# Two transformer layers on one core: the third batch's routing is moved beside the last value products, the fourth's by three tiles, and the first expert tiles are started beside the output product

## The chip, the core and the metric

The kernel runs on one core of a Trainium2 chip. The core has a matrix engine (TensorE, "PE" in the profile, with "PEld" for its weight loads), a vector engine (VectorE, "DVE"), an engine for pointwise functions (ScalarE, "ACT"), a general engine (GpSimd, "POOL") and a queue engine that issues most transfers (SyncE, "SP"). Each engine carries out its own list of instructions in the order in which the program lists them, and waits at semaphores for the others. The metric is the time of one execution in microseconds (us), measured on the device; lower is better.

## The reference, cut to what matters

Four sequences ("batches" 0 to 3) of 512 tokens, 128 wide, go through two layers, each an attention and a feed-forward part with a residual sum around it:

```python
x = x + attention0(layernorm(x))       # 16 heads of width 8, causal
x = x + experts(layernorm(x))          # 8 experts, two chosen for each token
x = x + attention1(layernorm(x))       # one shared key and value head, rotary
x = x + fp4_ffn(layernorm(x))
```

The experts part projects the normalised tokens, finds from the hyperbolic distance to 8 centroids the two nearest experts and their weights (the *routing*), and adds for each token the two experts' outputs `gelu(x @ W1 + b1) @ W2 + b2` with these weights. The change concerns the end of `attention0` and the beginning of the experts.

## The kernel before

**Steps.** A program function, `network_order`, writes out one list of steps by hand; each engine goes through this one list and issues its own part of every step. So the place of a step in the list is its place on every engine that it uses, and `merged(one, two)` spreads the steps of two lists evenly over each other (the step with index i of n stands at (i + 0.5)/n; in a tie the first list goes first).

**Attention 0.** For each batch b and group g of four heads: `S` (scores for the row maxima: PE lines 589 and 592, DVE line 828), `MP` and `MT` (the maxima are split on DVE and turned on PE, line 640), `ST` 0 to 9 (ten units of transposed scores: PE lines 613 and 616, then an exponential on ACT, line 715), `PV` (the value product: 32 matmuls, line 632, copied by ACT, line 756), `OT` (turned, line 670, and normalised on DVE, lines 847 and 848). `ST` has two PSUM banks, so a unit waits for the exponential of the one before the last. Each `PV` waits for all ten exponentials of its group and stands two units into the next group. After a batch's four groups come `ONT` (turned, line 676; ACT copy, line 761) and `WO` (the output product, line 682; DVE adds it to `x`, line 856). In the list, `steps0[3]` is batch 3's `S` beside batch 2's `ST`, `steps0[4]` (called `steps0[B]`, 55 steps) is batch 3's `ST`, and `steps0[5]` is `PV`, `OT`, `ONT`, `WO` of batch 3 alone.

**Routing.** Each batch goes through 16 steps: `LN` (DVE statistics, lines 1135 and 1138; a power on POOL, lines 1151 and 1152), `NORM` (DVE, line 1145), `XT` (four transposes on PE, line 1181; ACT copy, line 1263), `XH` (projection on PE, line 1186; ACT, line 1270), `SQ` (POOL, line 1462), `DOT` (16 small products on PE, lines 1192 and 1193; DVE copy, line 1298), `R0`, `R1`, `RA`, `RB`, `R2`, `R3`, `R4` (some 36 small DVE operations, lines 1412 to 1454, with a power on POOL behind `R0`, line 1465, and behind `R3`, line 1468), `CNT` (DVE, line 1305), `RANK` (PE, lines 1201 to 1204; DVE, lines 1308 and 1309) and `POS` (DVE, lines 1355 to 1389; the long form, lines 1361 to 1389, for batches 1 and 3). Then eight `SCAT` on POOL (line 1479) scatter the batch's rows, with an indirect transfer each, to their places in DRAM.

**Tiles.** The rows of batches 0 and 1 make 23 tiles of 128 rows, those of batches 2 and 3 another 23. A round r of `experts_order` holds the load of a tile some rounds ahead (`XG`, issued by SP, line 1168), its transpose `XTT` r (PE, line 1217; DVE splits it in two, lines 1317 and 1318), `H` r-1 (four products, lines 1230 to 1233, and a Gelu on ACT, line 1275), `HT` r-2 (line 1239; ACT, line 1280) and `Y` r-3 (lines 1251 and 1253). `with_round[r]` is what else follows in the list behind that round: before, the routing of batches 2 (rounds 0 to 8) and 3 (rounds 0 to 13).

**One PSUM bank for many.** `MT`, `XT`, `XH`, `DOT`, `RANK`, `OT`, `ONT` and `WO` all write the bank `misc`, and `take` makes each of them wait until the step that had it before it has been read:

```python
            def take(s, value):
                if free[0]:
                    pe.wait_ge(*free[0])
                free[0] = (s, value)
```

The waits that the change meets are these: `XT` on PE waits for its `NORM`; `WO` gives `misc` back when DVE has added it to `x` (`take(a["xdone"], b + 1)`); an `XTT` waits for the DVE split of the tile before it; the first load waits for the scatters; and the late weights (`LOADX`) stood ahead of it in SP's queue, with `LOADF`:

```python
            if name == "XT":
                pe.wait_ge(N["norm"], B + b + 1)
                take(M["xnT"], b + 1)
            elif name == "XTT":
                pe.wait_ge(ld_xg[n % XG], 16 * (n // XG + 1))
                if n:
                    pe.wait_ge(M["xsplit"], n)
                else:
                    pe.wait_ge(A[0]["oTs"], B * G)
```

Of the kernel before, what the change touches and what calls it, by code (L numbers as in the profile page):

```python
# [39 lines left out]
B, T, D = 4, 512, 128  # L40
# [13 lines left out]
XG, YB = 4, 3  # L54
# [95 lines left out]
def routing_order(b):  # L150

    return [(n, b, 0, 0) for n in ROUTING]


def pairs(name, b, n, tile=0):

    return (name, b, n, tile)


def experts_order():  # L160


    rounds = []
    last = HALVES * NTL
    for k in range(-2, last + 1):
        o = []
        if k == -2:
            o += [("XG", n, 0, 0) for n in range(XG)]
        if k + 2 < last:
            o += [("REG", k + 2, 0, 0), ("XTT", k + 2, 0, 0)]  # L170
        if 0 <= k + 1 < last:
            o.append(("H", k + 1, 0, 0))
        if 0 <= k < last:
            o.append(("HT", k, 0, 0))
        if k >= 1:
            o.append(("Y", k - 1, 0, 0))

        n = k + 2 + XG
        late = [NTL + 2 * (n - NTL - 2), NTL + 2 * (n - NTL - 2) + 1] if NTL + 2 <= n < NTL + 4 else []
        if n < last and not NTL <= n < NTL + XG:  # L180
            late = [n]
        o += [("XG", m, 0, 0) for m in late]
        rounds.append(o)
    return rounds
# [44 lines left out]
def merged(one, two):  # L229

    at = [((i + 0.5) / len(one), 0, i) for i in range(len(one))] + [((i + 0.5) / len(two), 1, i) for i in range(len(two))]
    return [(one, two)[w][i] for _, w, i in sorted(at)]


def network_order():

    def of(stage, steps):
        return [(stage, *step) for step in steps]

    def upto(steps, mark):  # L240
        at = steps.index(mark)
        return steps[:at], steps[at:]

    def setup(*names):
        return [("SETUP", n, 0, 0, 0) for n in names]
# [3 lines left out]
    o = of("A0", first0[:1]) + setup("QKCOLS") + of("A0", first0[1:2]) + setup("CLEAR")  # L249
# [3 lines left out]
    def flat(lists):  # L253
        return [step for r in lists for step in r]


    route = [of("M", routing_order(b)) for b in range(B)]
    scatter, gather = ([[("M", *pairs(n, b, m)) for m in range(2 * NB)] for b in range(B)] for n in ("SCAT", "GATH"))
# [3 lines left out]
    o += merged(first, zeros[:NTL]) + rest[:1]  # L262
    last, rest3 = upto(of("A0", steps0[3]), ("A0", "S", 3, 3, 0))
    o += merged(merged(rest[1:] + last, route[0]), merged(weights, zeros[NTL:]))
    o += merged(rest3, route[1][:3] + scatter[0][:2])
    late = 5 * len(steps0[B]) // 8
    o += merged(of("A0", steps0[B][:late]), merged(route[1][3:], scatter[0][2:]))
    o += merged(of("A0", steps0[B][late:]) + of("A0", steps0[B + 1]), route[2][:2] + scatter[1]) + setup("LOADX", "LOADF")

    rounds = [of("M", r) for r in experts_order()]  # L270
    quant = [[("SETUP", n, c, 0, 0)] for c in range(3) for n in ("QW", "QV", "TW")]


    with_round = {r: [] for r in range(len(rounds))}

    def put(r, *steps):
        with_round[r] += of("M", steps)

    for r, names in enumerate((("XT",), ("XH", "SQ"), ("DOT",), ("R0",), ("R1", "RA", "RB"), ("R2", "R3"), ("R4",), ("CNT", "RANK"), ("POS",))):
        put(r, *((n, 2, 0, 0) for n in names))  # L280
    for r, names in ((0, ("LN",)), (1, ("NORM",)), (3, ("XT",)), (4, ("XH", "SQ")), (6, ("DOT",)), (7, ("R0",)), (9, ("R1", "RA", "RB")),
                     (10, ("R2", "R3")), (11, ("R4", "CNT")), (12, ("RANK",)), (13, ("POS",))):
        put(r, *((n, 3, 0, 0) for n in names))
    for m in range(2 * NB):
        put(9 + m * 5 // 8, pairs("SCAT", 2, m, 9 + m * 5 // 8))
        put(14 + m * 3 // 4, pairs("SCAT", 3, m, 14 + m * 3 // 4))
    for m, step in enumerate(quant):
        with_round[16 + 2 * m] += step
    at = NTL + 3
# [7 lines left out]
        put(at + r, ("COMB", 1, t, 0))  # L297
    for r, n in ((12, "LN"), (13, "NORM")):
        with_round[at + r] += of("A1", [(n, 1, 0, 0)])
    o += flat(rounds[r] + with_round[r] for r in range(at + 14))  # L300

    early = steps1[0].index(("S", 0, 2, 0))
    moved = [("LN", 2, 0, 0), ("NORM", 2, 0, 0)]
# [19 lines left out]
def network(nc, z, wqkv, wout, cent, wp, bp, w1, b1, w2, b2, wq, bq, wk, bk, wv, bv, wo, bo,  # L323
            wg, wu, wd, rope_q, rope_k, pick, out):
    ctx = ExitStack()
    with ctx:
# [1328 lines left out]


        order = network_order()
        block = ctx.enter_context(nc.Block())

# [154 lines left out]
```

## Time and profile before

| | us |
|---|---|
| median of 3 runs | 691.24 (690.13 to 691.47) |
| the profiled execution, its own time | 690.41 |
| its span in the trace | 688.6 |

The span is what the engines' records cover; the execution's own time is 1.81 us longer. In the profile a line of the timeline gives the start, the duration, the engine, the line of the kernel, the operation with its output and inputs, how many of them were merged into it, and in brackets how long the engine had been idle before it and what ended that. `PEclk` is the clock that TensorE was granted, as a share of 2.4 GHz.

### The profile page before, as it was taken

The numbers are of one execution on the slowest core, as the hardware profiler recorded it, in microseconds if no ns is written. First come the engines' busy times: TensorE is split into PE (matmuls) and PEld (weight loads), VectorE is DVE, ScalarE is ACT, GpSimd is POOL, SyncE is SP. The second block draws the span as 40 slices with busy tenths as digits, with TensorE's granted clock in tenths as the row PEclk, the third lists the DMA queues.
The fourth block names the chain that finished last, engine by engine and source line by source line (L and its number), as shares of the span: only waits on it lengthen the run. The fifth ranks groups of instructions, "written<-read, shape, count | busy, mean of one in ns | idle before, by whom it ended". The sixth has DMA issues, their size and how long they took to land.

```text
span 688.6 us, 12898 instructions
## 1 busy us (share of the span) xinstructions
PE 576.2 (84%) x4502; PEld 388.3 (56%) x4502; DVE 466.5 (68%) x1155; ACT 339.0 (49%) x654; POOL 222.6 (32%) x224
## 2 busy tenths in 40 slices
PE   3586999999888859989988799488998999897775
PEld 1343566565644438778966566245645666445544
DVE  4689687859984625765556567857876878565981
ACT  2021667666666624435535142346656666764221
POOL 6511010222234322360454025622021102234784
PEclk9999999999999989999999899979999999999987
DMA  8527787866321131121224004203103110000001
GB/s 259 139 64 170 171 226 151 165 147 119 75 60 42 40 105 35 52 78 58 82 70 112 14 27 124 61 25 95 26 25 96 42 34 27 14 14 1 15 17 30
DMA packets 51295, 53.43 MB, mean 78 GB/s; under 512 B 6976, under 2 KB 44082, under 8 KB 51202
## 3 DMA queue, kind: packets, MB, share of 16 engines
q1 hardware_dynamic: 49185, 48.42, 27.8%
q0 software_dynamic: 2048, 4.20, 2.2%
q8 instruction: 38, 0.62, 0.4%
q14 instruction: 24, 0.19, 0.1%
HBM read 33.56 MB, written 21.10 MB: 79 GB/s over the span
## 4 chain that ended last, share of the span: by engine, by line
PE 37%; DVE 15%; POOL 5%; issue 4%; ACT 3%; DMA 1%; SPq 1%; POOLq 0%; DVEq 0%; ACTq 0%
PE ps L632 5%; PE ps L1251 4%; DVE mx L828 4%; PE ps L613 4%; PE ps L589 4%; PE ps L1535 2%; PE ps L658 2%; PE ps L1239 2%; PE ps L592 1%; ACT pT L715 1%; PE ps L1230 1%; DVE xn L1145 1%; PE ps L616 1%; DVE x L1326 1%; PE ps L1232 1%
## 5 line engine op out<-in xcount | busy, mean ns | idle before, releaser
L828 DVE TENSOR_REDUCE mx<-ps 128x2 f32<-128x1024 f32 (+2 forms) x192 | 195.8, 1040 | 64.8 <-PE ps L592 63.9
L715 ACT ACTIVATE pT<-ps 128x512 f32<-128x512 f32 x320 | 182.9, 596 | 53.1 <-PE ps L616 49.7
L592 PE MATMUL ps<-mask_qk,identb 128*128 128x128 bf16 (+2 forms) x352 | 87.2, 248 | 0.0
L616 PE MATMUL ps<-mask_kq,identb 128*128 128x128 bf16 (+1 forms) x320 | 81.4, 254 | 0.0
L632 PE MATMUL ps<-pT,vA 128*32 128x512 f32 (+3 forms) x1024 | 77.0, 435 | 1.4 <-ACT pT L715 1.4
L613 PE MATMUL ps<-stB,kA 128*128 128x512 bf16 (+3 forms) x256 | 61.5, 306 | 11.3 <-ACT pT L715 10.7
L613 PE MATMUL ps<-stB 128*128 128x512 bf16 (+3 forms) x256 | 61.2, 304 | 5.7 <-ACT pT L715 4.4
L589 PE MATMUL ps<-kA,stA 128*128 128x512 bf16 (+3 forms) x256 | 57.6, 307 | 9.4 <-DVE mx L828 8.4
L589 PE MATMUL ps<-stA 128*128 128x512 bf16 (+3 forms) x256 | 57.6, 306 | 8.1 <-DVE mx L828 4.6
L632 PEld LDWEIGHTS ps<-pT,vA 128*32 128x32 f32 x1024 | 40.1, 109 | 31.3 <-issue 20.1
L1275 ACT ACTIVATE pT<-ps 128x512 f32<-128x512 f32 x46 | 27.4, 596 | 61.5 <-PE ps L1233 61.4
L1251 PE MATMUL ps<-w_sb,pT 128*128 x368 | 49.8, 279 | 0.8 <-ACT pT L1285 0.8
L1251 PEld LDWEIGHTS ps<-w_sb,pT 128*128 128x128 f32 x368 | 45.8, 195 | 1.9 <-issue 1.8
L756 ACT ACTIVATE oT<-ps 128x512 f32<-128x512 f32 x32 | 19.1, 598 | 48.6 <-PE ps L632 48.6
L613 PEld LDWEIGHTS ps<-stB,kA 128*128 128x128 bf16 x256 | 21.5, 99 | 37.3 <-ACT pT L715 25.2
L589 PEld LDWEIGHTS ps<-stA 128*128 128x128 bf16 x256 | 24.0, 99 | 28.0 <-issue 11.0
L589 PEld LDWEIGHTS ps<-kA,stA 128*128 128x128 bf16 x256 | 23.7, 100 | 26.8 <-DVE mx L828 10.2
L616 PEld LDWEIGHTS ps<-mask_kq,identb 128*128 128x128 bf16 x320 | 31.7, 99 | 11.1 <-issue 1.6
L613 PEld LDWEIGHTS ps<-stB 128*128 128x128 bf16 x256 | 22.1, 99 | 27.3 <-ACT pT L715 15.0
L592 PEld LDWEIGHTS ps<-mask_qk,identb 128*128 128x128 bf16 x352 | 35.0, 100 | 2.2 <-issue 0.3
L722 ACT ACTIVATE mrow<-ps 12x512 bf16<-12x512 f32 x32 | 18.6, 581 | 28.2 <-PE ps L640 28.0
L869 POOL TENSOR_TENSOR part<-q,part 128x512 bf16<-128x512 f32 x8 | 9.2, 1164 | 60.3 <-ACT part L746 60.3
(300 smaller groups left out, 1133.2 us busy)
## 6 DMA issues: line engine op xcount, KB each, us to landing
stA<-stack_scratch SPq DMA_DIRECT2D x48, 192.0 KB, 3.3
stB<-stack_scratch SPq DMA_DIRECT2D x48, 192.0 KB, 3.9
stack_scratch<-part SPq DMA_DIRECT2D x12, 384.0 KB, 3.2
stack_scratch<-part SPq DMA_DIRECT2D x12, 256.0 KB, 3.2
pairs_scratch<-b1r SPq DMA_DIRECT2D x46, 64.0 KB
pT<-pairs_scratch SPq DMA_DIRECT2D x46, 64.0 KB, 1.9
outs_scratch<-pT SPq DMA_DIRECT2D x46, 64.0 KB, 1.5
w_lo<-w_scratch SPq DMA_DIRECT2D x8, 256.0 KB, 4.2
```

The source lines that it names most:

```text
L589: pe.matmul(ps[:, bank, at:at + w], stA[:, 0, h, qb * P:w], kk[:, 0:w], start=(at == 0), stop=False)
L592: last = pe.matmul(diagonal, identb[:], mask_qk[:].unsqueeze(1).broadcast_to([P, per, P]), start=False, stop=True)
L613: last = pe.matmul(bank[:, at:at + w], kk[:, kb * P:(kb + 1) * P], stB[:, 0, h, kb * P:T], start=(at == 0), stop=False)
L616: last = pe.matmul(blocks, identb[:], mask_kq[:].unsqueeze(1).broadcast_to(blocks.shape), start=False, stop=True)
L632: last = pe.matmul(ps[VW * j:VW * (j + 1), O_BANK, kb * P:T], vA[:, kb, g * HG + j if layer == 0 else 0, :], pT[:, g % 2, j, off:off + w], ...
L658: pe.matmul(misc[0:m, :], w[:], xnT[:], start=True, stop=True).then_inc(a[name.lower()], 1)
L715: act.activation(dst_, src, ACT.Exp, scale=SCALE).then_inc(a["ex"], 1)
L722: act.activation(mrow[32 * (g % 2):32 * (g % 2) + 3 * HG, :], misc[0:3 * HG, :], ACT.Copy).then_inc(a["negm"], 1)
L756: act.activation(oT[:], ps[:, O_BANK, :], ACT.Copy).then_inc(a["oTs"], 1)
L828: nc.vector.tensor_reduce(mx[:, g % 2, qb, heads[0]:heads[0] + nh], src, AX.X, ALU.max).then_inc(a["maxd"], 1)
L1251: pe.matmul(o, hT[:, n % 2, c * P:(c + 1) * P], w2e[:, bass.ds(tiles[n] + c * D, D)], start=(c == 0), stop=False)
L1275: act.activation(h_sb[:, n % 2, :], ps[:, S_BANK[1] + n % 2, :], ACT.Gelu).then_inc(M["ge"], 1)
```

## The change

The list of steps is altered in `network_order`; no step is added, removed or computed otherwise.

- Batch 1's routing is set closer: six of its steps instead of three (`LN` to `DOT`) and four `SCAT` of batch 0 instead of two are spread over the last 20 steps of `steps0[3]`; its other ten steps, `R0` to `POS`, with batch 0's last four `SCAT`, over the first 26 steps of `steps0[4]`, which end with `WO` of batch 2.
- The first 14 steps of batch 2's routing (`LN` to `CNT`) and batch 1's eight `SCAT` are spread over the other 29 steps of `steps0[4]`. `RANK` and `POS` of batch 2 go behind rounds 2 and 3.
- Behind them stand the first four loads of tiles (`sent`) and then `LOADX`; `LOADF` goes behind round 4.
- Round 0 (`XTT` 0) goes between `OT` and `ONT` of batch 3, round 1 (`XTT` 1 and `H` 0) between `ONT` and `WO`.
- Batch 3's routing goes behind rounds 2 to 12, and the `SCAT` of batch 2 start five rounds earlier, those of batch 3 one.

```diff
-    o += merged(rest3, route[1][:3] + scatter[0][:2])
-    late = 5 * len(steps0[B]) // 8
-    o += merged(of("A0", steps0[B][:late]), merged(route[1][3:], scatter[0][2:]))
-    o += merged(of("A0", steps0[B][late:]) + of("A0", steps0[B + 1]), route[2][:2] + scatter[1]) + setup("LOADX", "LOADF")
-
+    o += merged(rest3, route[1][:6] + scatter[0][:4])
+    third = steps0[B].index(("WO", B - 2, 0, 0)) + 1
+    o += merged(of("A0", steps0[B][:third]), merged(route[1][6:], scatter[0][4:]))
+    turn = iter(scatter[1])
+    placed = []
+    for n, step in enumerate(route[2][:14]):
+        placed += [step] + [next(turn) for _ in range(2 * (n in (0, 2, 4, 6)))]
     rounds = [of("M", r) for r in experts_order()]
+    sent = rounds[0][:XG]
+
+    o += merged(of("A0", steps0[B][third:]), placed) + sent + setup("LOADX")
+    pv, ot, ont, wo = of("A0", steps0[B + 1])
+    o += [pv, ot] + rounds[0][XG:] + [ont] + rounds[1] + [wo]
...
     def put(r, *steps):
-        with_round[r] += of("M", steps)
-
-    for r, names in enumerate((("XT",), ("XH", "SQ"), ("DOT",), ("R0",), ("R1", "RA", "RB"), ("R2", "R3"), ("R4",), ("CNT", "RANK"), ("POS",))):
-        put(r, *((n, 2, 0, 0) for n in names))
-    for r, names in ((0, ("LN",)), (1, ("NORM",)), (3, ("XT",)), (4, ("XH", "SQ")), (6, ("DOT",)), (7, ("R0",)), (9, ("R1", "RA", "RB")),
-                     (10, ("R2", "R3")), (11, ("R4", "CNT")), (12, ("RANK",)), (13, ("POS",))):
-        put(r, *((n, 3, 0, 0) for n in names))
+        with_round[r] += [step if step[0] == "M" else ("M", *step) for step in steps]
+
+    put(2, *route[2][14:15])
+    put(3, *route[2][15:])
+    for r, names in enumerate((("LN",), ("NORM",), ("XT",), ("XH", "SQ"), ("DOT",), ("R0",), ("R1", "RA", "RB"), ("R2", "R3"), ("R4", "CNT"),
+                               ("RANK",), ("POS",))):
+        put(r + 2, *((n, 3, 0, 0) for n in names))
+    with_round[4] += setup("LOADF")
     for m in range(2 * NB):
-        put(9 + m * 5 // 8, pairs("SCAT", 2, m, 9 + m * 5 // 8))
-        put(14 + m * 3 // 4, pairs("SCAT", 3, m, 14 + m * 3 // 4))
+        put(4 + m * 5 // 8, pairs("SCAT", 2, m, 4 + m * 5 // 8))
+        put(13 + m // 2, pairs("SCAT", 3, m, 13 + m // 2))
...
-    o += flat(rounds[r] + with_round[r] for r in range(at + 14))
+    o += flat(rounds[r] + with_round[r] for r in range(2, at + 14))
```

## Rows read from the trace of the kernel before

**Rows 1.** The page's first part: busy time of the matrix engine, share, instructions.

```profile
PE 576.2 (84%) x4502; PEld 388.3 (56%) x4502; DVE 466.5 (68%) x1155; ACT 339.0 (49%) x654; POOL 222.6 (32%) x224
```

**Rows 2.** Windows (between value products; one round): length; PE, PEld, DVE, ACT, POOL busy; PEclk; DMA.

```profile
205.71:215.61 9.90, 8.75 (x82) 5.20 (x79) 2.45 (x13) 6.74 (x13) 4.93 (x6) 1.00 0.15 32
215.61:226.40 10.79, 8.38 (x81) 4.88 (x80) 6.79 (x33) 6.16 (x13) 4.15 (x4) 1.00 0.25 66
226.40:234.63 8.23, 7.01 (x64) 3.19 (x63) 6.86 (x35) 6.40 (x12) 0.26 (x2) 1.00 0.16 42
...
301.30:305.40 4.10, 4.10 (x18) 3.56 (x18) 0.58 (x2) 1.20 (x2) 3.13 (x4) 0.58 0.13 38
```

**Rows 3.** Timeline of PE: the end of attention 0 and the first tiles (0, 3, 15 to 17).

```profile
245.50 0.66 PE L670 MATMUL ps<-ident,oT 128*128 128x128 f32 x4 [0.72 <-ACT oT L756]
...
248.33 1.13 PE L682 MATMUL ps<-wo_sb,on_all 128*128 128x128 f32 x8 [0.78 <-ACT on_all L761]
253.84 0.48 PE L1217 MATMUL ps<-ident,pT 128*128 128x128 f32 x1 [4.38 <-DMA pT<-pairs_scratch]
...
262.10 0.31 PE L1217 MATMUL ps<-ident,pT 128*128 128x128 f32 x1
...
301.28 0.30 PE L1217 MATMUL ps<-ident,pT 128*128 128x128 f32 x1 [3.10 <-DVE x_lo L1318]
...
305.52 0.30 PE L1217 MATMUL ps<-ident,pT 128*128 128x128 f32 x1
...
306.59 0.60 PE L1239 MATMUL ps<-ident,pT 128*128 128x128 f32 x4
...
307.99 0.30 PE L1217 MATMUL ps<-ident,pT 128*128 128x128 f32 x1
```

**Rows 4.** Timeline of PE around batch 1's transposes and `DOT`.

```profile
194.51 0.33 PE L640 MATMUL ps<-identb,mpart 128*12 128x128 bf16 x3 [1.96 <-DVE mpart L839]
...
194.74 2.32 PE L632 MATMUL ps<-pT,vA 128*32 128x512 f32 x29
...
199.46 0.66 PE L1181 MATMUL ps<-ident,w_sb 128*128 128x128 f32 x4 [0.73 <-DVE w_sb L1145]
...
203.60 1.02 PE L1186 MATMUL ps<-q,wp_sb 128*128 128x512 f32 x2
...
205.71 2.32 PE L632 MATMUL ps<-pT,vA 128*32 128x512 f32 x29
207.96 0.39 PE L1192 MATMUL ps<-cpT,q 128*128 128x8 f32 x2
...
209.77 0.38 PE L613 MATMUL ps<-stB 128*128 128x512 bf16 x1
```

**Rows 5.** Timeline of DVE: batch 1's `NORM`.

```profile
198.26 1.14 DVE L1145 SCALAR_TENSOR_TENSOR w_sb<-x,mv,rstd 128x128 f32<-128x128 f32 x4 [0.36 <-POOL rstd L1152]
```

**Rows 6.** Timeline of PE: `OT` behind `WO` of batch 2, and `RANK` of batch 1.

```profile
224.08 0.63 PE L670 MATMUL ps<-ident,oT 128*128 128x128 f32 x4 [1.38 <-DVE x L856]
...
225.47 0.18 PE L1201 MATMUL ps<-counted,earlier 128*128 128x32 bf16 x1 [0.44 <-DVE on_all L848]
```

**Rows 7.** Timeline of ACT: `ONT` of batch 2.

```profile
219.01 0.60 ACT L761 ACTIVATE on_all<-ps 128x512 f32<-128x512 f32 x1
```

**Rows 8.** Timeline of DVE: `WO` of batch 2, `RANK` and `POS` of batch 1, `LN`, `NORM`.

```profile
223.24 0.69 DVE L856 TENSOR_TENSOR x<-ps,x 128x512 f32<-128x512 f32 x1
...
225.78 0.19 DVE L1308 COPY rank<-ps 128x32 f32<-128x32 f32 x1 [0.46 <-PE ps L1204]
...
232.83 0.18 DVE L1389 TENSOR_SCALAR tid_i<-tid 128x23 int32<-128x23 f32 x1
232.91 0.86 DVE L1135 BATCH_NORM_STATS2 stats<-x 128x6 f32<-128x128 f32 x4
...
235.74 1.21 DVE L1145 SCALAR_TENSOR_TENSOR vraw<-x,mv,rstd 128x128 f32<-128x128 f32 x4 [1.55 <-issue]
```

**Rows 9.** PE's waits from 180 to 330: total, times, longest.

```profile
PE ps L1217 <- DVE x_lo L1318: 4.9, 4, 3.1
```

## The prediction

> **What bounds the kernel now.** The page gives PE 84% of the span, more than any other engine [rows 1]; but the list is a row of stages, so I read the stage that the change touches. The windows between value products show the end of attention 0: a group without routing takes 8.23 us, with ACT busy for 6.40 and PE for 7.01, and neither full, since a value product needs all exponentials of its group and holds PE meanwhile; groups 0 and 1 of batch 3, with batch 1's routing and a `WO` between, take 9.90 and 10.79 [rows 2]. Then PE's timeline from `OT` of batch 3 on: `OT` at 245.50, `WO` from 248.33, and 4.38 us of waiting for the rows of tile 0; tile 3's transpose comes at 262.10, 16.60 us after `OT` [rows 3]. From 305.52 to 307.99 a round takes 2.47 us with PE full; the longest wait is 3.10 us at 301.28, for the split of tile 14 on DVE [rows 3], where the long `POS` of batch 3 is queued in front of that split. The round behind that wait ran at 0.58 of the full clock (it began at the 1.2 GHz level) and took 305.52 - 301.28 = 4.24 us, so it lost 4.24 - 2.47 = 1.77 us [rows 2, 3].
>
> So PE's order sets the end, and wherever a step that waits for DVE stands in front of ready value products, it costs PE time.
>
> **Step 1, the last 20 steps of `steps0[3]`: batch 1's `XT` now stands in front of a value product.** With ten steps spread over 20, `LN` follows item 0, `NORM` item 2, `XT` item 4, `XH` item 6, `SQ` item 8, `DOT` item 10, so that PE's list reads `MT`, `XT`, `PV`. Before, `XT` stood behind `PV` and four units. On DVE nothing moves: `LN` stays between the maxima of `S` 0 and 1, `NORM` behind the latter; it starts at 198.26 and `XT` at 199.46 [rows 4, 5]. Before, PE spent the time until then on the value product from 194.74 and four units, until 199.46 - 0.73 = 198.73 [rows 4]. All that, 198.73 - 194.74 = 3.99 us, now comes behind `XT`: PE stands still for some 4.7 us (199.46 less the end of `MT`, which began its last part just before 194.74), ACT and DVE run out of work with it. `DOT` of batch 1, 209.77 - 207.96 = 1.81 us of PE [rows 4], moves from behind the next value product (205.71) to in front of it. That value product comes at 205.71 + 3.99 + 1.81 = 211.5: **+5.8**. Lower bound 4.6 (the 9.90 - 8.75 = 1.15 us in which PE is not busy in the window that loses `DOT` [rows 2] hide as much of the queue), upper 6.3 (`DOT` waits half a microsecond for `SQ`).
>
> **Step 2, group 0 of batch 3** loses `DOT` and becomes a plain group: 8.23 for 9.90 [rows 2], **-1.7**.
>
> **Step 3, group 1: `POS` of batch 1 now stands ahead of `WO`'s sum, and batch 2's `LN`, `NORM`, `XT` follow at once.** By the spread (14 steps over 26) `RANK` stands behind `ONT`, and `POS` behind the 25th item, directly ahead of `WO`. `misc` goes from `WO` to `OT` only when DVE has added `WO`; before, that already held PE for 1.38 us [rows 6]. From `PV`'s start: `RANK` needs `ONT`'s copy on ACT, which ends at 219.01 + 0.60, that is 4.0 us behind `PV` (215.61, the window's start) [rows 2, 7]. Then one after the other: RANK to its DVE copy 225.78 - 225.47 = 0.31 [rows 6, 8]; `RANK` and the long `POS` on DVE to the end of line 1389, 233.01 - 225.78 = 7.23; `WO`'s sum 0.69; `LN` with POOL's power, 232.91 to 235.74 = 2.83; `NORM` 1.21 [rows 8]; `XT` about 0.47 (as in rows 4, four transposes of which the last outlasts the issue), and one unit, 0.3. Sum 4.0 + 13.0 = 17.0 until the next value product, for 10.79 before [rows 2]: **+6.2**. On PE this is two waits: behind unit 8 of group 1 for `misc` (some 4.7 us: `OT` could start 3.5 us behind `RANK` and starts 8.2 behind it), and behind unit 0 of group 2 for `NORM` (some 2.5 us). I find no cover for it: the ten exponentials that could run are queued behind `OT` and `XT` on PE. Lower bound 4.5 (the value product was already held by DVE before), upper 6.5.
>
> **Step 4, group 2** takes `XH` (about 0.9: 1.02 with its tail) and `DOT` of batch 2 (1.81) [rows 4] on PE: 2.7, of which the 1.2 us that PE is not busy there (8.23 - 7.01 [rows 2]) hide between nothing and all; I take **+2.4**, since `DOT` holds back units in whose time ACT has nothing else. Group 3 has only DVE steps; `OT` of batch 3 comes behind them in time: 0. The eight `SCAT` have other POOL work around them, but are issued long before tile 0 is wanted: 0.
>
> **Step 5, the clock.** The wait of 3.10 us dropped the clock to 1.2 GHz and cost 1.77 [rows 2, 3]. Step 1's wait and step 3's first are both longer. The first falls on a full PE: **+1.8**. The second is followed by another wait, in whose shade part of the slow stretch lies: between 0 and 1.77, **+0.9**.
>
> The Trainium skill, TensorE: Matmul & The Clock Gate, section Terms, gives the penalty as the time below full clock times (1 - K/N), that is half of a stretch at 1.2 GHz. An estimate by it, with both stretches as long as the slow one in this trace (4.1 us), is 2 x 2.05 = 4.1 instead of 2.7, and the sum below would be +5.9 instead of +4.5; the row's 1.77 is what I use.
>
> **Step 6, the first tiles, counted from `OT` of batch 3.** The loads are issued ahead of `LOADX`, so `XTT` 0 follows `OT`, and the 4.38 us of waiting are gone. PE's own work until tile 3's transpose: `OT`, `ONT` about 0.45 each, `WO` 0.9 (less than its 1.13 with the tail), two `H` of about 0.8 without their transposes plus three transposes (306.59 - 305.52 = 1.07 for a transpose and an `H` [rows 3]), the first `HT` 0.45, `RANK` 0.2: 5.4 us. One wait remains, for `OT`'s normalisation on DVE ahead of `ONT` (as 0.78 for a copy ahead of `WO` [rows 3]): 6.0 in all. Before it was 16.60 [rows 3], with the slow clock behind the wait in it: **-10.6**. Behind tile 3 nothing is gained: batch 2's DVE work had been hidden behind PE there, batch 3's chain is placed just as close (one step a round), and its long `POS` still stands in front of a split, with the 3.10 us and the slow round [rows 3]; two DVE steps together in round 3 cost some 0.1 to 1, an easier start to batch 3's chain gives as much: 0. `LOADF`'s five issues delay SP in a round in which nothing waits for it: 0.
>
> **Sum.** 5.8 - 1.7 + 6.2 + 2.4 + 1.8 + 0.9 - 10.6 = +4.8; tile 23's rows, which come a few rounds earlier, may give back 0.3: **+4.5 us**. The profiled execution's own time, 690.41 (span 688.6 and 1.81 around it), becomes 694.9. The median of the runs, 691.24, is 0.83 higher, so I predict 695.7 as a median.
>
> **Rivals.**
> - *The clock stays up* or its loss is hidden (PE is waiting anyway): the sum is 4.5 - 2.7 = +1.8, 693.0. For it: after short waits (1.96 [rows 4]) nothing slow follows. Against: both waits are longer than 3.10.
> - *No change:* the lower bounds of steps 1, 3 and 4 hold together (4.6 - 1.7 + 4.5 + 1.5 = 8.9 instead of 12.7) with the clock's loss: 695.7 - 3.8 = 691.9.
> - *Faster: batch 3's chain no longer holds up tiles.* Its long `POS` in round 12 would fall beside a DVE that is free of batch 2, so that the waits of `XTT` for a split, 4.9 us in all with the 3.10 [rows 9], and the 1.77 us behind the longest go: 695.7 - 6.7 = 689.0. For it: before, `POS` of batch 2 ends right in front of `R1` of batch 3 on DVE. Against: `POS` alone lasts 7 us, and two rounds of PE 4.9. It decides as soon as more than 4.5 us of these 6.7 go; more than 5.9 for a measurable gain.
> - *The change does not start the tiles early:* the last scatters, behind `R0`'s power on POOL, land late, and `XTT` 0 waits as before, 4.4 us [rows 3]: 700.1. Against: they are issued more than 10 us ahead of `OT`.
>
> **Numbers.** Forecast (+3 to +7) 0.52; clock up 0.21; no change 0.13; faster 0.11; late loads 0.03. A run can be told from no change by about 0.2%, 1.4 us. Slower: 0.52 + 0.21 + 0.03 = 0.76; within 0.2%: 0.13; faster 0.11. The range, 691.2 to 699.5, runs from the no-change case to all upper bounds with both slow stretches whole (6.3 + 6.5 + 2.7 - 1.7 + 3.5 - 10.0 = +7.3, and some); it leaves out most of the faster case.
>
> **What would show it.** Right: PE idle for over 4 us in front of line 1181 the second time, released by DVE's line 1145, with the value product behind it; a second wait of over 4 us at line 670, released by line 856; 17 us between those two value products; the granted clock near 0.5 behind both; tile 3's transpose 6 us behind the last `OT`, and that `OT` near 261. Wrong: the value product at 194.7 as before, or a 3.10 us wait that is gone from tile 15.

## The result and the profile after

The changed kernel takes 701.48 us (median of 7 runs, 699.94 to 703.12), the kernel before beside it 691.62 (8 runs). The ratio is 1.0143, 95% interval [1.0125, 1.0162]: slower, by 9.9 us where 4.5 were forecast, and above the upper end of the range, 699.5. The profiled execution has a span of 700.1 us for 688.6 and 701.83 us of its own time. Every ratio below is to the kernel before as it was run beside that set of experiments. A few executions ran in a slower state, two of them among the ten of the first kernel with the tiles beside `ONT`, and ratios leave these out while medians do not.

The page's first part answers to [rows 1]. PE has the same 4502 instructions and is busy 7.2 us longer:

```profile
PE 583.4 (83%) x4502; PEld 390.4 (56%) x4502; DVE 467.7 (67%) x1155; ACT 338.8 (48%) x654; POOL 222.2 (32%) x224
```

The same products need more time: that is the clock. It is not of this one trace: the granted clock, averaged over the span, is 0.955 or 0.958 in all nine executions of the changed kernel, and 0.962 to 0.969 in the 13 of the kernel before that were run beside the first experiments. Where, PE's timeline tells, the same stretch as [rows 4, 6, 3] (lines stand 8 lower than in the kernel before):

```profile
195.68 0.39 PE L648 MATMUL ps<-identb,mpart 128*12 128x128 bf16 x4 [1.96 <-DVE mpart L847]
200.62 1.12 PE L1189 MATMUL ps<-ident,w_sb 128*128 128x128 f32 x4 [4.55 <-DVE w_sb L1153]
201.66 3.52 PE L640 MATMUL ps<-pT,vA 128*32 128x512 f32 x32
...
208.37 0.39 PE L1200 MATMUL ps<-cpT,q 128*128 128x8 f32 x2 [0.42 <-POOL q L1470]
...
216.62 2.32 PE L640 MATMUL ps<-pT,vA 128*32 128x512 f32 x29
...
237.30 0.63 PE L678 MATMUL ps<-ident,oT 128*128 128x128 f32 x4 [4.42 <-DVE x L864]
241.28 1.11 PE L1189 MATMUL ps<-ident,vraw 128*128 128x128 f32 x4 [2.56 <-DVE vraw L1153]
242.97 3.35 PE L640 MATMUL ps<-pT,vA 128*32 128x512 f32 x32
...
250.81 0.36 PE L1200 MATMUL ps<-cpT,q 128*128 128x8 f32 x2 [0.44 <-DVE on_all L856]
...
256.15 3.58 PE L640 MATMUL ps<-pT,vA 128*32 128x512 f32 x32
...
268.26 0.66 PE L678 MATMUL ps<-ident,oT 128*128 128x128 f32 x4 [0.72 <-ACT oT L764]
```

The three waits that the forecast named are there (4.55, 4.42, 2.56 us), each ahead of the step it named. A value product, 2.36 us at full clock, takes 3.35 to 3.58 three times. From `MT` to the last `OT` it is 268.26 - 195.68 = 72.6 us, before 245.50 - 194.51 = 51.0 [rows 3, 4]: +21.6, where steps 1 to 5 gave +15.4. The start, 195.68, is itself 1.2 us later, from code that the change doesn't touch: around 70 us, at a wait of 3.08 us for batch 0's row maxima, the clock takes 3.4 us in this trace and 1.7 in the trace before (length of the low stretch times what is missing of the clock).

Windows over the same stretch; the last number but two is PE's granted clock, and the length times what is missing of it is the time that a full PE loses:

```profile
200.62:205.10 4.48, 4.48 (x36) 1.81 (x36) 0.00 (x0) 0.60 (x1) 0.00 (x0) 0.62 0.02 4
205.12:210.83 5.71, 5.29 (x43) 3.82 (x40) 2.11 (x3) 2.98 (x6) 3.06 (x3) 1.00 0.03 11
210.83:214.30 3.47, 3.47 (x20) 2.44 (x18) 1.77 (x3) 1.67 (x3) 2.12 (x3) 0.51 0.16 57
...
237.30:242.97 5.67, 3.11 (x17) 2.00 (x17) 2.78 (x14) 1.66 (x3) 3.51 (x5) 0.58 0.36 86
242.97:251.70 8.73, 7.67 (x63) 3.83 (x62) 0.55 (x2) 5.04 (x10) 4.26 (x5) 0.88 0.09 30
251.70:256.15 4.45, 4.31 (x21) 2.70 (x20) 1.30 (x7) 1.71 (x3) 2.47 (x3) 0.52 0.04 15
256.15:259.67 3.52, 3.52 (x34) 1.16 (x33) 3.01 (x16) 0.68 (x2) 1.02 (x2) 0.64 0.11 37
```

Behind the waits the clock is low, as forecast: 4.48 x 0.38 = 1.70 us lost behind the first; of the low stretch around the other two, 1.9 us lie behind the third, where PE is full. But it falls twice more, at about 210.8 and 251.7, in or right behind `DOT`, with only 0.42 and 0.44 us of waiting just ahead of that: 3.47 x 0.49 = 1.70, and 4.45 x 0.48 + 3.52 x 0.36 = 3.4 us. Together 8.7 us, for the forecast's 2.7; as far as PE also waits in these stretches, a part of this costs no time.

The tiles, against [rows 3]:

```profile
269.24 0.30 PE L1225 MATMUL ps<-ident,pT 128*128 128x128 f32 x1 [0.33 <-issue]
...
274.66 0.30 PE L1225 MATMUL ps<-ident,pT 128*128 128x128 f32 x1
...
311.54 0.30 PE L1225 MATMUL ps<-ident,pT 128*128 128x128 f32 x1 [3.03 <-DVE x_lo L1326]
...
314.18 0.30 PE L1225 MATMUL ps<-ident,pT 128*128 128x128 f32 x1
```

Tile 3 follows the last `OT` by 274.66 - 268.26 = 6.40 us, for 16.60 before and 6.0 forecast: -10.2. The wait for the split behind batch 3's positions is there (3.03 us, a tile earlier), but the round behind it takes 2.64 us and not 4.24 [rows 2, 3]: 1.6 us that the forecast did not expect to get.

So two accounts can explain +21.6 instead of +15.4: the clock (step 5), or waits that steps 1 to 4 missed. And of the clock: do the falls in `DOT` follow from the long waits before them, or from `DOT`, sixteen products of 8 and 1 columns?

### The profile page after: what moved, and what is told of

Its sections match the earlier page's. It is cut to its first block, busy times and chain, and to the rows that moved or that the text cites. A ratio compares the mean times of both kernels' runs of the same rounds, so it can differ in the third digit from the quotient of the medians.

```text
span 700.1 us, 12899 instructions
## 1 busy us (share of the span) xinstructions
PE 583.4 (83%) x4502; PEld 390.4 (56%) x4502; DVE 467.7 (67%) x1155; ACT 338.8 (48%) x654; POOL 222.2 (32%) x224
## 4 chain that ended last, share of the span: by engine, by line
PE 34%; DVE 13%; ACT 3%; POOL 3%; issue 3%; DMA 0%; POOLq 0%; SPq 0%; DVEq 0%; ACTq 0%
PE ps L640 5%; PE ps L1259 4%; DVE mx L836 4%; PE ps L621 4%; PE ps L597 4%; PE ps L1543 2%; PE ps L666 2%; PE ps L1247 2%; PE ps L600 1%; ACT pT L723 1%; DVE xn L1153 1%; PE ps L624 1%; PE ps L1238 1%; PE ps L1240 1%; PE ps L1241 1%
## 5 line engine op out<-in xcount | busy, mean ns | idle before, releaser
L640 PE MATMUL ps<-pT,vA 128*32 128x512 f32 (+3 forms) x1024 | 80.3, 449 | 1.4 <-ACT pT L723 1.4
L621 PE MATMUL ps<-stB 128*128 128x512 bf16 (+3 forms) x256 | 63.0, 313 | 5.6 <-ACT pT L723 4.5
L621 PEld LDWEIGHTS ps<-stB,kA 128*128 128x128 bf16 x256 | 21.6, 99 | 37.4 <-ACT pT L723 25.2
L597 PEld LDWEIGHTS ps<-kA,stA 128*128 128x128 bf16 x256 | 23.7, 100 | 26.9 <-DVE mx L836 10.2
```

What stands on the lines that cost most here:

```text
L597: pe.matmul(ps[:, bank, at:at + w], stA[:, 0, h, qb * P:w], kk[:, 0:w], start=(at == 0), stop=False)
L621: last = pe.matmul(bank[:, at:at + w], kk[:, kb * P:(kb + 1) * P], stB[:, 0, h, kb * P:T], start=(at == 0), stop=False)
L640: last = pe.matmul(ps[VW * j:VW * (j + 1), O_BANK, kb * P:T], vA[:, kb, g * HG + j if layer == 0 else 0, :], pT[:, g % 2, j, off:off + w], ...
```

## The experiments

**Work in the waits, work in `DOT`, and both.** Three kernels add products to the changed kernel whose results nothing reads; what it computes is the same.

```
 def busy(pe, n, i):        # n products of 512 columns into a free bank
     pe.wait_ge(A[0]["oTs"], i)
     for _ in range(n): pe.matmul(ps[:, O_BANK, :], identb[:], ...)
 XT:  + if b in (1, 2): busy(pe, (19, 10)[b - 1], (10, 13)[b - 1])
 OT:  + if layer == 0 and i == 12: busy(pe, 19, 13)
```

> The changed kernel with products of 512 columns, whose results are not used, put into the three long waits of TensorE in the routing stretch: 19 ahead of XT of batch 1 (4.55 us of waiting in the changed kernel's trace), 19 ahead of the group transpose OT behind the WO of batch 2 (4.42 us) and 10 ahead of XT of batch 2 (2.56 us). At 0.216 us for one at full clock they take 4.1, 4.1 and 2.2 us, so they end inside the waits. Theory A, all the slow stretches follow from the long waits, those that begin inside the small products DOT too: the granted clock stays at 1.00 from 200 to 265 us and about 8.7 us come back. Theory B, the small products of DOT bring the clock down by themselves: only the stretches right behind the three waits go, 1.70 + 0.85 + 1.02 = 3.6 us come back, and the falls in DOT of batches 1 and 2 stay. Theory C, the excess lies in waits and not in the clock: the time stays where it was, within 1 us.

It took 699.4 us, ratio to before 1.0121 [1.0091, 1.0151] (the changed kernel 1.0143 [1.0125, 1.0162], so the intervals overlap; what follows is read from the trace). PE's timeline and windows of this kernel:

```profile
200.84 0.66 PE L1199 MATMUL ps<-ident,w_sb 128*128 128x128 f32 x4 [0.34 <-DVE w_sb L1161]
...
213.56 2.32 PE L646 MATMUL ps<-pT,vA 128*32 128x512 f32 x29
...
250.28 3.19 PE L646 MATMUL ps<-pT,vA 128*32 128x512 f32 x32
...
262.00 0.65 PE L686 MATMUL ps<-ident,oT 128*128 128x128 f32 x4 [0.72 <-ACT oT L772]
```

```profile
195.90:213.46 17.56, 16.07 (x128) 9.49 (x131) 9.66 (x26) 7.34 (x13) 6.62 (x8) 1.00 0.06 20
...
221.82:239.13 17.31, 14.98 (x112) 8.09 (x112) 11.05 (x51) 6.82 (x14) 6.54 (x7) 1.00 0.22 58
...
248.00:250.28 2.28, 1.83 (x11) 0.79 (x8) 0.91 (x6) 1.55 (x3) 1.66 (x2) 0.63 0.02 7
```

The products lie in the waits and delay nothing (`XT` 4.94 us behind `MT`, as in the changed kernel). With them the clock is 1.00 to 248 us: the fall at `DOT` of batch 1 is gone too, as theory A has it. The one behind `DOT` of batch 2 stays, as theory B has it, at half its length. From `MT` to `OT` it is 66.1 us, 6.5 less; C is out. Of these 6.5 only 3.5 are left at the last tile's transpose: low clock came back in two stretches of the tiles where the changed kernel has none, among them the round behind the split's wait, 3.74 us at 0.69 in place of 2.64.

```
 DOT:  + if b in (1, 2): busy(pe, 2, (11, 14)[b - 1])       # ahead of its wait
       for t in range(NB):
           + if b in (1, 2): busy(pe, 1, (11, 14)[b - 1])
```

> The changed kernel with six products of 512 columns, whose results are not used, at each DOT of batches 1 and 2: two ahead of its wait and one ahead of each of its four rounds of small products, the long waits left as they are. They cost some 2 x 6 x 0.216 = 2.6 us at full clock, of which some 0.9 us lie in the waits of 0.42 and 0.44 us ahead of DOT, so 1.7 us net. Theory B (DOT's small products bring the clock down): the falls at 210.8 us and 251.7 us go, 1.70 + 2.14 + 1.27 = 5.1 us come back, less 1.7: about 3.4 us faster than the changed kernel. Theory A (aftermath of the long waits): the falls come all the same, and the products are added: 1.7 us slower, or more where they run at the low clock.

702.6 us, ratio 1.0168 [1.0140, 1.0196]. In its windows at the two `DOT`s, and at the third wait between them:

```profile
207.82:215.41 7.59, 7.02 (x61) 5.17 (x61) 4.33 (x12) 3.88 (x8) 4.86 (x6) 1.00 0.14 43
236.18:241.78 5.60, 3.94 (x17) 2.58 (x17) 2.78 (x14) 1.73 (x3) 3.44 (x4) 0.50 0.37 87
241.78:246.20 4.42, 4.26 (x37) 1.62 (x38) 0.00 (x0) 1.08 (x3) 1.91 (x2) 0.64 0.13 45
249.59:254.55 4.96, 4.51 (x36) 3.15 (x33) 1.04 (x6) 2.01 (x5) 2.89 (x4) 1.00 0.08 26
```

Both falls at `DOT` are gone, though the long waits ahead of them stay: theory B. From `MT` to `OT` it is 69.6 us, only 2.9 less, since the slow stretch at the second and third wait grew (236.18 to 246.20). The span is the changed kernel's, 700.1 us: two falls among the tiles, at 309 and 364 us, which the changed kernel's trace does not have, took the 2.9 back. The execution's own time lies 3.2 us above its span here, 1.7 in the changed kernel; why is open, and the ratio is higher for it.

The third has both edits:

> The changed kernel with the unused products of both earlier kernels together: 19, 19 and 10 products of 512 columns in the three long waits, and six at each DOT of batches 1 and 2. With the waits filled alone, MT to the last group transpose OT of attention 0 took 66.1 us, with DOT filled alone 69.6, in the changed kernel 72.6, in the kernel before 51.0. Theory 1, the excess over the forecast is time at the low clock and nothing else: no slow stretch is left between 197 and 262 us, and MT to OT takes 72.6 - 8.7 + 1.0 (products not covered by waits) = 65 us, which is 51.0 and the 12.7 us of steps 1 to 4, and 1.0 of products, within 1 us. Theory 2, a part of the excess is waits that the forecast missed: the clock is up and MT to OT stays above 67 us. Of the total, since slow stretches of the tiles came back in both kernels before, 697 to 700 us.

700.73 us, ratio 1.0141 [1.0062, 1.0219]. From `MT` to `OT` 67.0 us, and the granted clock is 1.00 from 202.4 to 263; one fall came unasked, at 197, behind the 1.96 us of waiting ahead of `MT` that every kernel here has, so that the 19 products took 5.96 us instead of 4.27 and held `XT` back by 1.2:

```profile
196.57 5.96 PE L577 MATMUL ps<-identb 128*128 128x512 bf16 x19
202.37 0.60 PE L1199 MATMUL ps<-ident,w_sb 128*128 128x128 f32 x4
```

67.0 less 1.2, less 0.5 for the products at the first `DOT` (12.55 us from its value product to the next, 12.03 in the kernel with the waits filled) and 0.9 at the second (four of 0.216) leaves 64.4 us at full clock: 13.4 more than before. (The 0.9 is an estimate: 0.216 is what each further product adds in the row of ten of the kernel with the waits filled.) The kernel with the waits filled gives the same by its windows: +6.46 to the second value product (213.56 - 195.90 = 17.66 for 11.20 in [rows 4]), -1.64 (8.26 to the third for 9.90), +6.52 (17.31 for 10.79), and +2.07 in group 2 (250.28 - 239.13 = 11.15, less 2.28 x 0.37 = 0.85, for 8.23): 13.4. So waits and products cost 13.4 (steps 1 to 4: 12.7), and the clock 21.6 - 13.4 = **8.2** (step 5: 2.7). Theory 1 holds but for the 0.7 us by which waits and products were mis-sized, and one fall did come.

**Step 1 alone, on the kernel before.**

```
-o += merged(rest3, route[1][:3] + scatter[0][:2])
+o += merged(rest3, route[1][:6] + scatter[0][:4])
 ...                          merged(route[1][6:], scatter[0][4:])
```

> The kernel before with step 1 alone: XT of batch 1 ahead of the value product and XH, SQ, DOT and two more scatters beside that product's units, as in the changed kernel; everything behind it (position, WO, loads, tiles) as before. From MT to the second value product before took 11.1 us and the changed kernel 20.8. The forecast's steps: 5.8 for the wait and 1.8 for the slow stretch behind it give 18.7; what the changed kernel's trace shows, a second fall of 1.7 us behind DOT, gives 20.4. Less the 1.7 us of step 2, the kernel is 5.9 us slower than before by the forecast and 7.6 us by the trace. Rival: some of it comes back at the tiles' rows, which wait for scatters that nothing here brings forward: then still 5 us or more.

698.91 us, ratio 1.0100 [1.0070, 1.0131]: 7 us slower. Timeline and windows:

```profile
196.96 0.39 PE L640 MATMUL ps<-identb,mpart 128*12 128x128 bf16 x4 [1.96 <-DVE mpart L839]
201.90 1.11 PE L1181 MATMUL ps<-ident,w_sb 128*128 128x128 f32 x4 [4.55 <-DVE w_sb L1145]
```

```profile
201.90:206.50 4.60, 4.59 (x36) 1.92 (x38) 0.00 (x0) 0.60 (x1) 0.00 (x0) 0.62 0.02 4
211.50:216.00 4.50, 4.50 (x29) 3.36 (x29) 2.15 (x5) 1.79 (x3) 2.77 (x3) 0.62 0.17 58
```

The second value product comes 20.9 us behind `MT`, as in the changed kernel (216.62 - 195.68 = 20.94), near the sum with a second fall (20.4) and not the one by the forecast's steps (18.7). Both falls are there without the rest of the change.

**Step 1 undone, in the changed kernel.**

```
-o += merged(rest3, route[1][:6] + scatter[0][:4])
+behind = {0: [LN], 2: [NORM], 9: [XT], 11: [XH], 12: [SQ], 16: [DOT]}   # after which step of rest3; four SCAT of batch 0 at 14 to 18
```

> The changed kernel with one part undone: the transpose XT of batch 1 stands behind the value product and four units again, as in the kernel before, with XH, SQ, DOT and the scatters of batch 0 spread behind it; all that follows stays. The 4.55 us wait goes, with the four transposes 0.5 us of work no longer waited on. By the forecast's step 1 (5.8 us) and the slow stretch right behind the wait (1.70 us), 6 us come back at least, where the fall at DOT of batch 1 stays (theory B, DOT itself); 7.7 us where that fall was an aftermath of the wait and goes too (theory A). If the time between MT and the second value product does not drop below 13 us, step 1 was not the cause.

697.67 us, ratio 1.0101 [1.0079, 1.0122], about 3 us less than the changed kernel, whose interval begins above this one's end. `XT` waits 0.72 us, and `MT` to `OT` is 66.3 us, 6.3 less. PE's line of `DOT` of batch 1, and the window behind it:

```profile
204.25 0.36 PE L1203 MATMUL ps<-cpT,q 128*128 128x8 f32 x2 [0.29 <-DVE on_all L859]
```

```profile
205.20:209.10 3.90, 3.38 (x21) 2.15 (x22) 1.07 (x6) 1.79 (x3) 3.18 (x4) 0.59 0.22 79
```

The clock falls at `DOT` all the same, with 0.29 us of waiting ahead of it and none over 2 us in the ten us before: theory B for this place. The second value product comes 15.0 us behind `MT`, 5.9 less than in the changed kernel, but not below the 13 us that were named as the test of step 1. That bound was too low: of the 3.8 us that stay above the 11.2 of the kernel before, `DOT` ahead of the value product is 1.8 and the fall 1.7, and neither was undone here. By the spans (695.1 for 700.1, of which 1.45 is an earlier start) nearly half of the 6.3 went again in the tiles. So `XT`'s place was the cause of the 4.55 us wait; what it costs the whole kernel depends on the falls elsewhere.

**Step 3 undone in part.**

```
+where = [s for s in route[1][6:] if s[1] == "POS"]     # taken out of the list ahead of WO
-    placed += [step] + [next(turn) for ...]
+    placed += [step] + where * (n == 1) + [next(turn) for ...]    # behind NORM of batch 2
```

> The changed kernel with step 3 undone in part: on VectorE the positions POS of batch 1 stand behind the sum of WO of batch 2 and behind LN and NORM of batch 2, not ahead of them. The forecast priced the position ahead of the sum and XT at once at 6.2 us together; the trace of the changed kernel has 4.42 us ahead of OT, 2.56 ahead of XT and 1.9 us of slow clock there. If step 3's reason holds, the wait ahead of OT falls below 1 us, and with the slow stretch behind it 5 us come back, 696.5 us. Rival: the 7.5 us of POS only move, and hold the next on_all or the scatters of batch 1, whose rows the first tiles need: less than 2 us come back.

702.01 us, ratio 1.0150 [1.0098, 1.0203]: nothing came back. PE's timeline:

```profile
232.83 0.63 PE L679 MATMUL ps<-ident,oT 128*128 128x128 f32 x4 [0.22 <-DVE x L865]
...
249.67 0.59 PE L1201 MATMUL ps<-cpT,q 128*128 128x8 f32 x2 [3.46 <-POOL q L1471]
```

The wait ahead of `OT` is gone, so the position was what held it. But `DOT` of batch 2 now waits 3.46 us for POOL's square, and POOL's timeline shows why:

```profile
243.66 1.09 POOL L1488 DMA_INDIRECT pairs_scratch<-w_sb,pos_i  x1 [8.21 <-DVE tid_i L1398]
...
248.57 1.05 POOL L1471 TENSOR_TENSOR q<-q 128x512 f32<-128x512 f32 x1
```

Four scatters of batch 1 stand in front of that square, and the first of them waits 8.21 us for the positions. The rival held: in this order the positions are due early, whichever engine is made to wait for them.

**The routing alone, with the loads and the first tiles as before.**

```
-o += merged(..., placed) + sent + setup("LOADX")
-o += [pv, ot] + rounds[0][XG:] + [ont] + rounds[1] + [wo]
+o += merged(..., placed) + setup("LOADX", "LOADF")
+o += of("A0", steps0[B + 1])              # rounds from 0 on behind it
```

> The changed kernel with the loads and the first tiles undone: routing of batches 1 to 3 and the scatters as changed, but the weights' loads ahead of the rows' and the first two rounds of tiles behind the last WO, as in the kernel before. By steps 1 to 5 of the forecast alone, with what the clock took in the changed kernel: 10.2 us more than the changed kernel, 711.7 us. Rival: in the kernel before the rows were late because the scatters were late, not because the weights stood ahead of them; with the scatters early the wait of 4.38 us is short in this kernel as well, and it takes 706 to 708 us.

705.99 us, ratio 1.0212 [1.0131, 1.0293]. The rival held. PE's timeline at the first tile, and the queue's wait for the scatters ahead of the weights' loads (start 240.8, 19.3 us):

```profile
273.56 0.33 PE L1223 MATMUL ps<-ident,pT 128*128 128x128 f32 x1
```

```profile
SPq L930 <- DMA pairs_scratch<-w_sb,pos_i: 19.3, 1, 19.3
```

`LOADX` waits for all scatters of batches 0 and 1. In this kernel that wait ends at 260.1. `LOADF` then waits for the last value product, so that the rows are issued only at 271.4; but PE still has `ONT` and `WO` to do, and does not wait at the first tile (273.56) although the weights stand ahead of the rows. Tile 3 comes 8.5 us behind `OT`. In the kernel before, the wait for the scatters ended only at 247.1, behind the start of the last `OT` (245.50). So, taken in this order, 8.1 of the 10.2 us of step 6 come with the routing's order (the scatters early, batch 2's routing out of the first rounds) and 2.1 with the loads and the interleaving. (This kernel's span is 4.8 us longer than the changed kernel's, not 2.1: it starts 1.4 later, and the round behind the split's wait is slow, 3.88 us for 2.64.)

**The loads alone, on the kernel before.**

```
-o += merged(...) + setup("LOADX", "LOADF")
+o += merged(...) + rounds[0][:XG] + setup("LOADX") + rounds[0][XG:]      # LOADF behind round 4
```

> The kernel before with one part of the change alone: the loads of the first tiles' rows are issued ahead of the expert weights', and the loads LOADF after round 4; routing and the order on TensorE as before. By the forecast's step 6 the wait of 4.38 us ahead of the first tile's transpose goes, since the scatters it needs are issued well before, and of the slow rounds behind that wait some 1.8 us: about 6 us faster than the kernel before, 685.5 us. Rival: the rows are bound by the scatters and not by the weights ahead of them in the queue: then the wait stays above 3 us and the time within 1.5 us of the kernel before. Second rival: the weights come late at the first products H and WO of the tiles: the wait moves there.

689.27 us, ratio 0.9978 [0.9963, 0.9993]: faster by 1.5 to 2 us, a third of what was expected. First SP's queue in the kernel before, behind its wait for the scatters; then PE's timeline and windows of this kernel:

```profile
247.10 0.95 SPq L926 DMA_DIRECT2D w_sb<-in_L_ffn_W_dram  x2
...
251.56 7.29 SPq L1168 DMA_DIRECT2D pT<-pairs_scratch  x7
```

```profile
250.68 1.13 PE L683 MATMUL ps<-wo_sb,on_all 128*128 128x128 f32 x8 [0.78 <-ACT on_all L762]
251.69 0.30 PE L1218 MATMUL ps<-ident,pT 128*128 128x128 f32 x1
...
257.88 0.39 PE L1193 MATMUL ps<-cpT,q 128*128 128x8 f32 x2 [0.46 <-POOL q L1463]
...
259.69 0.31 PE L1218 MATMUL ps<-ident,pT 128*128 128x128 f32 x1
...
264.23 0.27 PE L1218 MATMUL ps<-ident,pT 128*128 128x128 f32 x1
```

```profile
152.00:156.00 4.00, 3.99 (x28) 3.19 (x29) 1.12 (x2) 1.24 (x3) 0.00 (x0) 0.77 0.01 4
...
258.00:264.00 6.00, 6.00 (x36) 5.50 (x37) 0.83 (x4) 1.34 (x4) 1.01 (x1) 0.72 0.00 0
```

In the kernel before, issuing the seven weights' loads held the rows for another 251.56 - 247.10 = 4.46 us behind the scatters. Here the wait of 4.38 us is gone, and tile 3 comes 4.8 us nearer to `OT` (11.84 for 16.60): with the scatters as late as before, the loads' place is worth that much alone. Then the clock falls at `DOT` of batch 2 (0.72 over 6 us, 1.7 lost), which it did not in the kernel before, and tile 4 is only 3.1 nearer. The window from 152 lies behind `DOT` of batch 0, which no kernel changes. It costs 1.7 us here and makes the stretch start later by as much; in the traces of the kernel before and of the changed kernel the clock is 1.00 there.

**Towards a version that beats both.** Four kernels build on the loads alone. First 13 products of 512 columns in the wait behind batch 3's positions (`XTT` 15):

> The kernel before with the loads of the first tiles' rows ahead of the weights' (689.3 us), and 13 unused products of 512 columns, 2.8 us at full clock, in the wait of 3.08 us for x_lo ahead of tile 15. Theory: the slow round behind that wait (4.24 us against 2.46) follows from the wait; it goes, and the tiles end 1.7 us earlier, 687.6 us. Rival: a fall comes at about this time anyway and lands in one of the next rounds: no change, 689.3 us, with a round of about 4.2 us within the next ten.

689.93 us, ratio 0.9954 [0.9918, 0.9991]. The windows are the round behind that wait and a stretch of later tiles:

```profile
298.95:301.57 2.62, 2.62 (x18) 2.34 (x19) 0.58 (x2) 1.08 (x2) 1.92 (x2) 1.00 0.07 25
...
350.00:354.00 4.00, 3.22 (x8) 1.80 (x7) 0.99 (x3) 0.60 (x1) 1.79 (x2) 0.57 0.18 49
```

The round takes 2.62 us at clock 1.00, for 4.24: the theory's place is right. The fall at 350, which the kernel with the loads alone does not have, then takes part of it back, and the ratio's interval overlaps that of the loads alone.

Then the scatters of batch 1 ahead of `LN` of batch 2 on POOL, and the first tiles beside `ONT` and `WO`:

```
+m = m[:k] + [scatters of batch 1] + [the rest, without NORM of batch 2]     # k: place of LN
+o += m + rounds[0][:XG] + setup("LOADX") + [pv, ot, norm] + rounds[0][XG:] + [ont] + rounds[1] + [wo]
+o += with_round[0] + rounds[2] + with_round[1] + rounds[3] + ...
```

> The kernel before with the part of the change that lies behind the routing alone: the rows' loads ahead of the weights', the scatters of batch 1 ahead of the layer norm LN of batch 2 on GpSimd (where that norm waited 10 us with seven scatters behind it), the first two tiles' transposes beside the output product as in the changed kernel, and batch 2's XT, XH and DOT each behind a round of tiles; batches 1 and 2 are routed where the kernel before routes them. With the loads alone it took 689.3 us, and from OT to the transpose of tile 3 11.8 us; the changed kernel takes 6.4 there, this one has XT of batch 2 (0.9 us) more: 4 us less, about 685 us. Rival: the rows come too late for the place beside ONT, the wait is moved ahead of WO, and it stays at 689 us or above.

689.47 us, ratio 0.9934 [0.9889, 0.9979]. Tile 3 is 9.6 us behind `OT`, but tile 4 is 15.1 (16.4 with the loads alone), and again a fall (263 to 267, 1.3 us behind `DOT`'s last product) takes the rest: the rival's time, for another reason than the rival's. With `NORM` behind `WO` and batch 2's steps two rounds later:

> The kernel with the rows' loads ahead of the weights', the scatters ahead of LN and the first tiles beside the output product (689.5 us, 687.7 us span), with batch 2's NORM behind the WO and its XT, XH and DOT two rounds later, batch 3's chain one or two rounds later. The waits of 0.94 us (x_lo ahead of the second tile) and 0.88 us (x ahead of XT) should go: OT to the transpose of tile 4 took 15.1 us there, 13.5 expected, and the kernel ends 1.5 us earlier. Rival: the fall behind DOT of batch 2 or another takes as much again, or the rows of the later tiles come late because the scatters start a round later: no gain.

687.63 us, ratio 0.9949 [0.9924, 0.9975]. Tile 4 comes 11.5 us behind `OT`, 13.5 expected; `DOT` of batch 2 now stands behind it, and no fall follows. The ratio is no lower than the last kernel's, though: a wait of 2.65 us for a split has come at tile 12. With products at `DOT` of batch 2 and in the wait of `XTT` 16:

> The same kernel with unused products of 512 columns: one ahead of each of the four rounds of DOT of batch 2 (0.9 us at full clock) and 13 in the wait for x_lo behind batch 3's positions (2.8 us, inside a wait of 3.0). If DOT and that wait each bring the clock down, two falls of 1.7 us go and 2.5 us come back against the kernel without them. Rival: with the clock as the trace of the tile filler showed, a fall comes later instead (there one at 350 us, worth 0.9 to 1.3 us): 0 to 1 us comes back.

688.61 us, ratio 0.9944 [0.9917, 0.9971]: the same. There was no fall at `DOT` to remove, and in this execution others came at 196, 226 and 250. All four lie some 0.5% below the kernel before and some 2% below the changed kernel, and their intervals overlap: which is best stays open.

**What brings the clock down.** Of the 14 traces, those in which a fall follows `DOT` within some three microseconds:

| `DOT` of | in which kernels | falls |
|---|---|---|
| batch 0, the same code and place | all | 7 of 14 |
| batch 1, right behind a value product | before and the five with its order | 0 of 6 |
| batch 1, beside units, 4.55 us of waiting some 8 us earlier | changed, routing only, step 1 only, step 3 undone | 4 of 4 |
| the same, that wait filled / taken away | waits filled / step 1 undone | 0 of 1 / 1 of 1 |
| batch 2, between groups, clock up until then | changed, routing only, step 1 undone, waits filled | 4 of 4 |
| batch 2, among tiles | before, loads alone, tile filler, both tile orders, step 1 only | 3 of 6 |
| either, with 512-column products between | filled `DOT`, both filled, last tile kernel | 0 of 5 |
| batch 3, among tiles | all | 0 of 14 |

Neither theory alone holds. The clock can fall at `DOT` without a long wait ahead of it (0.29 us, step 1 undone), and filling the long wait has kept it up there once; it does not always fall, and with work between `DOT`'s products it fell in none of five. What decides between these cases stays open. A long wait is no surer: the wait of 3.08 us around 65 to 68 us, in code that all 14 kernels share, goes with a loss to the clock of 1.7 us in 7 traces, 3.4 in 5 and none in 2. The Trainium skill, TensorE: Matmul & The Clock Gate, section Part 1: The HAM clock gate, says of a kernel's start that the number of slow products there differs from run to run of the same kernel. The like is seen here in the middle of a kernel: batch 0's `DOT`, the same instructions at the same place, has a fall in 7 of 14 traces.

## Why the prediction was wrong

The direction was right and each of the three waits came where it was named; the size was not, and the time lies above the range.

- **Step 1 (+5.8):** 6.5 with the clock up, a little above its upper bound of 6.3. The wait was 4.55 for 4.7. **Step 2 (-1.7):** -1.6. **Step 3 (+6.2):** 6.5, in two waits of 4.42 and 2.56 for 4.7 and 2.5. **Step 4 (+2.4):** 2.1. Together, before rounding, 13.4 for 12.7.
- **Step 5, the clock (+2.7), is the step that failed.** It came to 8.2. It counted one fall behind each of two long waits, at the price of one row (3.10 us of waiting, 1.77 lost), and took `DOT` for 1.8 us of products like any other, without a term for the clock. In the new places the clock fell twice more, in or behind `DOT`, 1.7 and up to 3.4 us, with less than half a microsecond of waiting just ahead. The trace before shows four `DOT`s and no fall at any, but one trace was too little to leave the term out: the first of these four has a fall in 7 of 14 traces. The spans of the two traces differ by 11.5 us, 7.0 more than forecast, and 5.5 of these 7.0 are this step. The rest nearly cancels: the later start (1.2), the waits (0.7), step 6 (0.4), the round at full clock (-1.6), and 0.8 behind tile 3 that no run explains. (The medians differ by 9.9 us.) The estimate by the Trainium skill, TensorE: Matmul & The Clock Gate, section Terms, 4.1 instead of 2.7, was too low for the same reason, the two falls that were not counted; its rule for the price of one fall agrees with the trace (4.10 us at 0.58 are 1.72 by it, and that round took 1.77 longer [rows 2, 3]).
- **Step 6 (-10.6):** -10.2. The size was right, the reason only in part: it credited the loads' place with ending the wait. On the kernel before that place alone does end it and is worth 4.8 at tile 3; but with the routing's order as changed there is no wait at the first tile even with the weights ahead of the rows, and loads and interleaving together add 2.1.
- **Behind tile 3** the 3.10 us wait stayed (3.03), as forecast, but the slow round behind it did not: -1.6 in this trace. Of the seven traces with this order of the tiles, the round takes 2.64 us in three and 3.74 to 4.09 in four (routing only and waits filled among them), so the 1.6 us were luck and no work of the order.
- **The rivals:** the clock did not stay up, the opposite; batch 3's positions still hold a tile; the rows were not late.

## What to carry to other kernels

Price a moved step also by what it does to the matrix engine's clock: a run of products with few columns, put where no large ones surround it, can cost as much through the clock as by its own length, and a long wait can cost more than its length. One trace without a fall is not proof that there is none; look for the same instructions in several executions, and let the range hold one or two falls more than the trace shows. Before crediting a transfer's new place, ask what the transfer ahead of it waits for, and for how long its issues hold the queue: here both waited for the same scatters, and the place was worth 4.46 us of issues where the scatters were late and little where they were early.

## What the runs showed of the hardware

- Sixteen products of 8 and 1 columns, 1.8 us, were followed by a fall of the granted clock from 1.00 to 0.50 with as little as 0.29 us of idle just ahead; one fall cost a full PE 1.7 us (3.47 us at 0.51), some twice that. The same instructions at the same place (batch 0) had it in 7 of 14 traces, and where they did, what follows started up to 1.7 us later. With 512-column products between them there was no fall in five of five.
- The same wait of 3.08 us, in code that all kernels share, went with a loss to the clock of 0, 1.7 or 3.4 us (2, 7 and 5 traces): the price of a wait read from one trace is one draw.
- Products of 512 columns in a wait kept the clock up (a wait of 4.55 us filled with 19 of them: 1.00 behind it, 0.62 without), but not each time: with both edits one fall came among those products. By the ratios the whole kernel gained only 1.5 us of the 8.2 (1.0121 for 1.0143, with overlapping intervals): other falls came later, as in the round behind the split's wait (2.64 us in the changed kernel's trace, 3.74 with the waits filled).
